# Gated attention and expert layers, fp32 on one core: the last transposes, the last step's product order and the last stores

## The edit

The turns of `open_rows` are marked `is_transpose`; they write to the same places of the same banks, with the same `start` and `stop`, and the row products are added to them as before. In `down_rows` of the last step, the two `hh` products of the last tile are moved behind the `hl` products of tiles 0 and 1, which end the first pair. The four stores of 128 KB at the end become two of 256 KB: SyncE stores the first pair when `add_pair` has done it, ScalarE the second, on its own DMA queue, which nothing else uses.

```diff
@@ SyncE
                 load(i)
                 if WHOLE <= i < TT:
                     move_keys(A[0], i)
-            store(HT, TT)
-            sp.wait_ge(stored, 16 * TT)
+            sp.wait_ge(F.x_done, TT + HT + 2)
+            sp.dma_start(out_v[:, HT:HT + 2, :], x[:, HT:HT + 2, :]).then_inc(stored, 16)
+            sp.wait_ge(stored, 16 * (HT + 2))
@@ ScalarE
                 if s + 2 in START:
                     layer_norm(A[1], START[s + 2] * HT + 1)
                     q_copy(A[1], START[s + 2] * HT)
+            act.wait_ge(F.x_done, 2 * TT)
+            act.dma_start(out.rearrange("(t p) d -> p t d", p=P)[:, HT + 2:TT, :], x[:, HT + 2:TT, :]
+                          ).then_inc(stored, 16)
@@ TensorE
                     for h in range(KC):
                         nc.tensor.matmul(bank[BACK[1][t]][:, t % 2 * DM + h * P:t % 2 * DM + (h + 1) * P],
                                          ot[:, h, t * P:(t + 1) * P], ident[:], start=(t % 2 == 0 and h == 0), stop=False,
-                                         skip_group_check=True)
+                                         is_transpose=True, skip_group_check=True)
@@ TensorE
             def down_rows(s):
 
+                ahead = HT - 1 if last(s) else HT
                 pe.wait_ge(F.hh_ready, s + 1)
-                for t in range(HT):
+                for t in range(ahead):
                     down_row(s, t, hh, wh)
                     down_row(s, t, hh, wl)
                 pe.wait_ge(F.h_split, s + 1)
                 for t in range(HT):
+                    if t == 2:
+                        for late in range(ahead, HT):
+                            down_row(s, late, hh, wh)
+                            down_row(s, late, hh, wl)
                     done = down_row(s, t, hl, wh)
                     if last(s) and t % 2:
                         done.then_inc(F.pair_done, 1)
```

## The computation

```python
def _L1_ffn_ref(hidden_states, gate_w, w_gate_proj, w_up_proj, w_down_proj):
    ...
    x = hidden_states.reshape(-1, H)
    router_logits = x @ gate_w.T
    masked_w, _count = _masked_routing(router_logits)      # top 8 of 32, softmax
    g = jnp.einsum('th,eih->tei', x, w_gate_proj)          # E=32, I=96, H=256
    u = jnp.einsum('th,eih->tei', x, w_up_proj)
    h = jax.nn.silu(g) * u
    h = h * masked_w[:, :, None]
    out = jnp.einsum('tei,ehi->th', h, w_down_proj)
    return out.reshape(B, S, H)
...
x = x + jnp.tanh(g_xattn[1]) * _L1_xattn_ref(_layernorm(x, axis=-1), ctx_512, ctx_512, L1_xattn_Wc, L1_xattn_bc)
x = x + jnp.tanh(g_ffn[1]) * _L1_ffn_ref(_layernorm(x, axis=-1), L1_ffn_gate_w, ...)
return x
```

## The kernel as it stood

| | before |
|---|---|
| time, median of 3 runs | 410.05 us (409.54 to 410.12) |
| span of the profiled execution | 407.8 us |
| TensorE busy (matmuls) | 379.6 us, 93% |
| VectorE, ScalarE, GpSimd busy | 298.3, 223.0, 183.5 us |
| mean granted TensorE clock | 1.000 |

### Profiler output for the unedited kernel

How to read it: one execution, slowest core, us unless ns; L and a number is a source line. 1 busy time by engine, 2 the same in 40 slices (tenths; PEclk the granted TensorE clock), 3 DMA queues, 4 the chain that set the end, 5 groups by cost and what they waited for, 6 DMA issues and landing times.

```text
span 407.8 us, 6942 instructions
## 1 busy us (share of the span) xinstructions
PE 379.6 (93%) x2274; PEld 329.9 (81%) x2274; DVE 298.3 (73%) x604; ACT 223.0 (55%) x447; POOL 183.5 (45%) x207
## 2 busy tenths in 40 slices
PE   6798999999989898699999999999999999999995
PEld 6687889999889797578788878888788888888885
DVE  5689688798688866777677767676877666666664
ACT  4789876567755545455645454444453444545440
POOL 5978443613662113655434245543354353544410
PEclk9999999999999999999999999999999999999999
DMA  5911111110000100222222221222332343323101
GB/s 128 311 32 53 49 21 41 51 45 2 0 10 20 20 6 2 78 79 79 79 77 57 74 80 39 78 79 83 94 94 80 114 131 90 105 82 112 40 0 51
DMA packets 20818, 27.16 MB, mean 67 GB/s; under 512 B 10928, under 2 KB 13616, under 8 KB 20784
## 3 DMA queue, kind: packets, MB, share of 16 engines
q1 hardware_dynamic: 20784, 26.73, 22.8%
HBM read 24.36 MB, written 1.05 MB: 62 GB/s over the span
## 4 chain that ended last, share of the span: by engine, by line
PE 53%; DVE 3%; issue 2%; POOL 1%; ACT 1%; DVEq 0%; ACTq 0%; POOLq 0%
PE bank L1344 15%; PE bank L1346 15%; PE bank L1345 15%; PE bank L1241 1%; PE bank L1264 1%; PE bank L1222 1%; PE bank L1202 1%; PE bank L1463 1%; POOL wl L586 1%; PE bank L1433 1%; DVE t_t L1036 1%; DVE h_t L1053 1%; DVE t_t L1029 1%; PE bank L1428 1%; DVE hl L1058 0%
## 5 line engine op out<-in xcount | busy, mean ns | idle before, releaser
L586 POOL TENSOR_TENSOR wl<-wraw,wh 128x768 fp32r<-128x768 f32 x48 | 88.9, 1851 | 102.3 <-DVE hl L1058 102.3
L1344 PE MATMUL bank<-xh,wh 128*128 128x512 f32 (+1 forms) x280 | 105.5, 377 | 2.5 <-DVE t_t L1029 2.3
L1346 PE MATMUL bank<-xh,wl 128*128 128x512 f32 (+1 forms) x280 | 99.9, 357 | 0.0
L1345 PE MATMUL bank<-xl,wh 128*128 128x512 f32 (+1 forms) x280 | 99.8, 357 | 0.0
L687 ACT ACTIVATE hh<-h_t 128x512 fp32r<-128x512 f32 (+1 forms) x72 | 40.3, 559 | 90.5 <-DVE h_t L1053 79.4
L1058 DVE TENSOR_TENSOR hl<-h_t,hh 128x512 fp32r<-128x512 f32 (+1 forms) x72 | 45.6, 633 | 24.7 <-ACT hh L687 24.5
L1029 DVE SCALAR_TENSOR_TENSOR t_t<-s_t,bank 128x512 f32<-128x512 f32 (+1 forms) x72 | 42.9, 596 | 24.8 <-ACT s_t L831 24.5
L1344 PEld LDWEIGHTS bank<-xh,wh 128*128 128x128 f32 x280 | 52.8, 189 | 10.0 <-issue 2.8
L1346 PEld LDWEIGHTS bank<-xh,wl 128*128 128x128 f32 x280 | 52.7, 188 | 7.9
L1345 PEld LDWEIGHTS bank<-xl,wh 128*128 128x128 f32 x280 | 52.9, 189 | 6.8
L1344 PE MATMUL bank<-hh,wh 128*128 128x512 f32 (+1 forms) x140 | 50.0, 357 | 2.1 <-DVE hl L1058 2.0
(11 more groups left out here) (121 smaller groups left out, 579.8 us busy)
## 6 DMA issues: line engine op xcount, KB each, us to landing
wraw<-w SPq DMA_DIRECT2D x54, 384.0 KB, 3.1
kbd<-khl SPq DMA_DIRECT2D x80, 8.0 KB
out<-x SPq DMA_DIRECT2D x8, 128.0 KB, 2.4
kbd<-khl SPq DMA_DIRECT2D x40, 16.0 KB
x<-x_in SPq DMA_DIRECT2D x2, 256.0 KB, 3.7
ctx_v<-ctx_in SPq DMA_DIRECT2D x2, 256.0 KB, 6.5
x<-x_in SPq DMA_DIRECT2D x1, 512.0 KB, 5.8
ot<-sel_in SPq DMA_DIRECT2D x1, 512.0 KB, 5.3
```

The costliest lines, as they stand in the source:

```text
L586: ops.tensor_tensor(wl[:, slot, :], src, wh[:, slot, :].bitcast(F32), ALU.subtract).then_inc(F.w_split, 1)
L1344: nc.tensor.matmul(o, wh[:, slot, w_sl], rh, start=first, stop=False, skip_group_check=reopened)
L1345: nc.tensor.matmul(o, wh[:, slot, w_sl], rl, start=False, stop=False, skip_group_check=reopened)
L1346: return nc.tensor.matmul(o, wl[:, slot, w_sl], rh, start=False, stop=stop, skip_group_check=reopened)
```

## Measured

Run time stayed within half a per cent, down by 0.35%.

| | before | after |
|---|---|---|
| time, median | 410.05 us (409.54 to 410.13, 5 runs) | 408.22 us (408.14 to 408.89, 5 runs) |
| span of the profiled execution | 407.8 us | 406.1 us |

The ratio of after to before is 0.9965, 95% interval 0.9953 to 0.9977: faster by 0.9 to 1.9 us. The ratio makes 1.4 us (410.05 x 0.0035); the medians lie 1.8 us apart. The profiled execution of after is itself a run of 408.22 us.

The account below looks back on a forecast made before the run. The prediction took TensorE as the bound where the change acts; 0.95 us (turns), 0.24 us (order of products) and 0.3 us (stores) summed to about 1.5 us, giving 408.5 us, between 407.5 and 409.5.

Parts of the forecast that it names:

- strongest counter-case: At the last store: ScalarE's only transfer starts slowly, lands at 409.6, some 2 us later; time 412 us; slower given 0.04.

## Looking back

### Why the prediction was right

The forecast was 408.5 us, 1.5 us less than before, as a sum of three terms at the end of the kernel. Measured were 408.22 us, 1.8 us less by the medians and 1.4 us by the ratio (0.9 to 1.9 by its interval). The main cause is the turns: with the turns alone changed, the kernel took 409.07 us against 410.19 us for the kernel before beside it, 1.1 us less (0.5 to 1.4), and with everything but the turns changed 409.69 us, 0.5 us less.

**The turns.** The forecast was one pass instead of two for each of eight turns, 0.95 us less, all on the path to the end. In the trace the plain products took 16 passes and the last `up` started 1.81 us after the first of them; as transposes they took 8 passes and `up` started after 0.84 us, 0.97 us less. The size came from two transposes elsewhere in the kernel that took 0.27 us in the chain of waits, so 1.1 us for eight; eight took 1.09 us. That close agreement is partly luck. 0.27 us is how long a single transpose lasts; the two overlapped, and the matmul behind them began 0.19 us after the first (304.36 against 304.17 us in the kernel before). Eight of them delayed the next matmul by 0.105 us each, not 0.135 us, and the 0.25 us that the last one still ran (1.09 - 0.84) made up the rest. It all reached the end because the multiply behind `up` had 1.40 us of waiting for TensorE to give up. It kept 0.45 us, so VectorE's own chain did not become the limit. The Trainium skill, on the page "Perfetto Trace Analysis", section "Transposes", says to run logical transposes in the transpose mode and not as a standard matmul. The trace agrees: 1.09 us in the chain as transposes against 2.05 us as products, with the row products added to the same banks afterwards.

**The order.** The forecast was 0.24 us, two row products of 0.12 us taken out from ahead of the first pair's last product. From the last `h_t` to the end of the sums it was 4.40 us with the old order and 4.16 to 4.18 us with the new one, with turns of either kind. No kernel ran with the order alone, so this rests on the traces. VectorE takes the two pairs back to back in 1.41 us in every trace, so that the start of the first pair alone sets the end of the sums.

**The stores.** The forecast was 0.3 us: 0.72 us of waiting in one queue saved, 0.4 us given back because a larger store lands later. Both sides were there. The wait fell from 0.72 to 0.03 us, and the landing rose from 1.7-1.8 us for 128 KB to 2.3 us for 256 KB, by 0.4 to 0.5 us. The term was a little too large: from the end of the sums to the end of the span three traces with two stores take 2.69 to 2.75 us, three with four 2.94 to 3.00 us, so 0.25 us in the mean.

**What was misjudged in that term** is the reason for the gain. The forecast credited ScalarE's queue, and its strongest counter-case was a slow start of that queue. The first and only store on it landed 2.3 us after its issue, like SyncE's. But it was not needed: with both pair stores issued by SyncE the kernel had a ratio to before of 0.9962 against 0.9965 with two queues, and the second issue started 0.02 us after the sums against 0.03. One issue takes 0.40 us and a pair's sum on VectorE 0.7 us, so two issues never meet in the queue. It was going from four issues to two that ended the wait. The Trainium skill, on the page "DMA: Bandwidth & Descriptors", section "Rules for kernel authors", says of spreading DMAs over issuing engines that it "only saves sequencer issue time". The trace agrees: the landing is 2.3 us on one queue or two, and here there was no issue time left to save.

**The rest of the difference.** The three parts add to 0.96 + 0.24 + 0.25, about 1.4 us, which is what the ratio of the times makes. The two profiled executions lie another 0.3 us apart, ahead of the first turn, where the programs do the same work: an `hl` of VectorE at 154.5 us took 0.39 us in the changed kernel's trace and 0.98 us in that of before, beside the same work on GpSimd, and from there on that trace lay 0.29 us ahead. With the turns alone changed it was short too; with other mixes of the parts it was long, so no part of the change is shown to cause it. The forecast had no term for it: that the measured median lies 0.3 us below 408.5 us is nothing that the forecast accounts for.

### What to carry to other kernels

A turn by the identity that was written as a plain fp32 product cost two passes here, and as a transpose one (16 against 8 for eight turns), also where products are added to the same bank afterwards; look for it where TensorE alone holds the end. Before counting such a saving, read the idle time of the instruction behind it: that is how much it can follow. At the end of a kernel, compare the distance between a store's data being ready and its issue with what a larger store lands later; a second queue saves issue time, and here, with 0.66 us between two issues of 0.40 us, there was none to save.

### What the hardware showed beside this

TensorE's clock fell in one stretch of the changed kernel without cost to the end. The stretches of 1 us around it (busy time and instructions of TensorE, granted clock, DMA share and rate):

```profile
165.00:166.00 1.00, 0.00 (x0) 1.00 0.83 301
166.00:167.00 1.00, 0.47 (x4) 1.00 0.12 46
167.00:168.00 1.00, 1.00 (x8) 0.84 0.00 0
168.00:169.00 1.00, 1.00 (x4) 0.50 0.00 0
169.00:170.00 1.00, 1.00 (x4) 0.50 0.55 92
170.00:171.00 1.00, 1.00 (x6) 0.50 0.74 292
171.00:172.00 1.00, 1.00 (x6) 0.95 0.05 17
```

From about 167.7 to 171.1 us the granted clock was 0.50, the lower of its two levels (1.2 instead of 2.4 GHz). Ahead of it TensorE had waited 1.81 us for `hl`. The kernel before had the same wait of 1.81 us in that place, and its clock stayed at 1.00 from 160 to 180 us. The kernel with the turns alone changed and the one with both pair stores on one queue showed the fall too (mean 0.85 and 0.90 from 160 to 170 us, where the changed kernel had 0.88). None of the three lost time by it, as each lay about as far from the trace of before at the first turn as it had at 157 us (0.31 and 0.29 us ahead; with the turns alone 0.01 us ahead and 0.01 us behind; with one queue 0.04 and 0.05 us behind). In the kernel before, TensorE waited another 0.57 and 0.95 us for VectorE just behind that place; in the changed kernel both are all but gone, filled by the slower matmuls. A fall is not always free: with the turns alone changed the clock was at 0.50 from 14 to 16 us as well, and there a VectorE reduction (`mx`) that began at 17.69 us in the kernel before began at 18.26 us. What lets the clock fall in one run and not in another stays open.
